# Softmax totals of two heads in four 32-column tiles, and the last feed-forward layer stores its own output

**Profile.** How to read it: one execution, slowest core, us unless ns; L and a number is a source line. 1 busy time by engine, 2 the same in 40 slices (tenths; PEclk the granted TensorE clock), 3 DMA queues, 4 the chain that set the end, 5 groups by cost and what they waited for, 6 DMA issues and landing times. The chain is left out here.

```text
span 3156.8 us, 71255 instructions
## 1 busy us (share of the span) xinstructions
PE 2921.6 (93%) x29442; PEld 1445.3 (46%) x29442; DVE 2231.5 (71%) x2703; ACT 1941.4 (61%) x2643; POOL 504.8 (16%) x569
## 2 busy tenths in 40 slices
PE   5999999999999999999999797899996997989988
PEld 3444444444444444444445355222224665557655
DVE  6888888888878888888878876100006886778866
ACT  5665655656656656556556523799994775247741
POOL 0000000000001000000000010200002773247710
PEclk9999999999999999999999899999998999999999
DMA  2000000000000000000000002111101001000000
GB/s 80 8 2 7 3 2 7 3 2 9 2 7 4 2 7 3 2 2 3 2 2 2 32 1 88 62 28 28 37 19 52 15 8 40 20 14 21 1 1 27
DMA packets 30037, 51.69 MB, mean 16 GB/s; under 512 B 6072, under 2 KB 22539, under 8 KB 28555
## 3 DMA queue, kind: packets, MB, share of 16 engines
q1 hardware_dynamic: 29706, 46.91, 4.7%
HBM read 41.04 MB, written 5.83 MB: 15 GB/s over the span
## 5 line engine op out<-in xcount | busy, mean ns | idle before, releaser
L767 ACT ACTIVATE a_probs<-PS 128x1024 f32<-128x1024 f32 x928 | 949.2, 1024 | 589.2 <-PE PS L521 582.5
L534 PE MATMUL PS<-a_probs,a_V 64*64 64x512 f32 x7424 | 974.3, 590 | 5.8 <-DVE a_heads_outT L954 5.3
L998 DVE TENSOR_TENSOR a_prob_sums<-a_prob_sums,a_probs 128x1024 f32<-128x1024 f32 x512 | 628.4, 1227 | 125.8 <-ACT a_probs L767 102.7
L995 DVE SCALAR_TENSOR_TENSOR a_prob_sums<-a_probs,a_valid,a_prob_sums 128x1024 f32<-128x1024 f32 x384 | 498.5, 1298 | 70.5 <-ACT a_probs L767 60.3
L1816 ACT ACTIVATE c_probs<-PS 128x1024 f32<-128x1024 f32 (+1 forms) x416 | 382.4, 1085 | 8.7 <-PE PS L1735 7.0
L521 PE MATMUL PS<-a_Q_hi,a_K_hi 64*64 64x512 f16 x3712 | 380.5, 381 | 4.4 <-ACT a_probs L767 4.4
L521 PE MATMUL PS<-a_Q_hi,a_K_lo 64*64 64x512 f16 x3712 | 378.1, 377 | 2.9 <-issue 2.9
L521 PE MATMUL PS<-a_Q_lo,a_K_hi 64*64 64x512 f16 x3712 | 378.7, 377 | 1.9 <-issue 1.9
L534 PEld LDWEIGHTS PS<-a_probs,a_V 64*64 64x64 f32 x7424 | 286.8, 133 | 168.5 <-issue 21.0
L67 POOL CAST a_heads_hi<-a_heads_outT 128x512 f16<-128x512 f32 x31 | 49.6, 1601 | 1468.8 <-DVE a_heads_outT L967 1468.8
L521 PEld LDWEIGHTS PS<-a_Q_hi,a_K_hi 64*64 64x64 f16 x3712 | 117.0, 106 | 273.4 <-issue 267.8
(11 more groups left out here) (346 smaller groups left out, 4413.5 us busy)
## 6 DMA issues: line engine op xcount, KB each, us to landing
c_Qop<-q_part SPq DMA_DIRECT2D x96, 64.0 KB, 2.3
c_Kop<-k_part SPq DMA_DIRECT2D x96, 50.0 KB, 2.0
d_raw<-in_l1f_w_dram SPq DMA_DIRECT2D x18, 256.0 KB, 3.2
d_tables<-in_rotary_dram SPq DMA_DIRECT2D x2, 2048.0 KB, 10.7
X<-in_x_dram SPq DMA_DIRECT2D x2, 1024.0 KB, 10.0
out_dram<-X SPq DMA_DIRECT2D x4, 512.0 KB, 3.5
c_cT<-in_ctxT_dram SPq DMA_DIRECT2D x1, 1601.0 KB, 6.5
a_probs<-in_ctx_dram SPq DMA_DIRECT2D x3, 512.0 KB, 5.5
```

Source lines behind the costliest of these rows:

```text
L534: last = nc.tensor.matmul(m.PS[64 * h:64 * h + 64, PVB + g, :], V[e][rows, s, 64 * h:64 * h + 64], probs[n % 4][rows, h * BANK:(h + 1) * B ...
L767: nc.scalar.activation(probs[n % 4][:], m.PS[:, b0:b0 + 2, :].rearrange("p b c -> p (b c)"), ACT.Exp).then_inc(exped, 1)
L995: nc.vector.scalar_tensor_tensor(out=sums, in0=new, scalar=valid[:, s:s + 1], in1=sums, op0=ALU.mult, op1=ALU.add).then_inc(summed, 1)
L998: nc.vector.tensor_tensor(sums, sums, new, ALU.add).then_inc(summed, 1)
```

**Old kernel.**

| what | value |
|---|---|
| time, median of 3 (lowest, highest) | 3161.93 us (3158.17, 3164.2) |
| the profiled execution's own time | 3158.64 us |
| its span | 3156.8 us |
| TensorE matmul busy | 2921.6 us, 93% |
| VectorE busy | 2231.5 us, 71% |
| ScalarE busy | 1941.4 us, 61% |
| TensorE busy tenths in 40 slices | 5999999999999999999999797899996997989988 |
| totals, L544 | 128 records, 618 ns median of one |
| exponential, L767 | 928, 1024 ns each; 589.2 us idle before them, 582.5 of it for the scores |
| sum of probabilities, L998 | 512, 1227 ns each; 125.8 us idle before them, 102.7 of it for ScalarE |
| reciprocal of 128x128, L962 | 128, 950 ns each, 121.5 us |
| cast of 128x512 on VectorE, at 3134.80 us | 0.43 us |
| last stores | 4 of 512 KB |

**Task.**

```python
# _L0_xattn_ref: 16 heads of 64; 2048 queries; keys are 1601 context rows and the 2048 latents
sim = jnp.einsum('bhqd,bhfd->bhqf', q, k)
sim = sim - jax.lax.stop_gradient(jnp.max(sim, axis=-1, keepdims=True))
sim = jnp.where(kv_mask, sim, -jnp.inf)
alphas = jax.nn.softmax(sim, axis=-1)
out = jnp.einsum('bhqf,bhfd->bhqd', alphas, v)
...
# _L1_ffn_ref, twice: shifted windowed attention, then
h = a * jax.nn.gelu(g, approximate=False)
x = x + h @ w2 + b2
...
x = x + jnp.tanh(g_xattn[0]) * _L0_xattn_ref(ctx_1024, mask, _layernorm(x, axis=-1), ...)
x = x + jnp.tanh(g_ffn[0]) * _L0_ffn_ref(_layernorm(x, axis=-1), ...)
x = x + jnp.tanh(g_xattn[1]) * _L1_xattn_ref(_layernorm(x, axis=-1), ctx_1024, ctx_1024, ...)
x = x + jnp.tanh(g_ffn[1]) * _L1_ffn_ref(_layernorm(x, axis=-1), ...)
```

**Change tried.** The total of a chunk becomes four products, of 32 columns of ones by 256 elements, each in its own column tile of the array, where it was two, of 64 columns by 512. The result then holds both heads' sums in 256 columns, each head's two halves in 32 partitions each. Two reciprocals of 128 columns take the place of four, and six copies of 32 partitions by 256 elements on VectorE (`widen`) spread them to the layout of the heads. In the last feed-forward layer VectorE adds gated `Z` and the gated bias to `X` before the chunk's product is done, then adds the gated product to `X` in one operation, and two tiles (256 KB) are stored after each. The block behind the last layer is gone.

```diff
--- before.py
+++ after.py
@@ -270,7 +270,7 @@
         V = [sb(f"V{e}", [P, KT, P]) for e in range(2)]
         probs = [sb(f"probs{i}", [P, 2 * BANK]) for i in range(4)]
         prob_sums = [sb(f"prob_sums{i}", [P, 2 * BANK]) for i in range(2)]
-        ones = sb("ones", [P, AD])
+        ones = sb("ones", [P, 32])
 
         wqkv = [sb(f"w{n}", [P, DK, P]) for n in "qkv"]
         w_hi, w_lo = ([sb(f"w{n}_{part}", [P, DK, P], fp16) for n in "qkv"] for part in ("hi", "lo"))
@@ -307,7 +307,7 @@
         PVB, TOTAL, UNIT = 4, 6, 7
 
 
-        PARTS = 4
+        PARTS, HALF = 2, BANK // 2
 
         MIX_AT = {12: (0, 1), 15: (2, 3), 18: (4, 5), 21: (6, 7)}
 
@@ -320,8 +320,10 @@
 
         SPLIT_AT, FIRST_SPLIT_AT = 104, 2
         LATE_TOTAL_AT, TOTAL_AT = 3, {33: 0, 62: 1, 91: 2}
-        INVERT_AT = {n + 1 + j: (c, j) for n, c in TOTAL_AT.items() for j in range(PARTS + 1)}
-        INVERT_AT.update({LATE_TOTAL_AT + 1 + j: (CHUNKS - 1, j) for j in range(PARTS + 1)})
+        INVERT_AT = {n + 1 + j: (c, j) for n, c in TOTAL_AT.items() for j in range(PARTS + 2)}
+        INVERT_AT.update({LATE_TOTAL_AT + 1 + j: (CHUNKS - 1, j) for j in range(PARTS + 2)})
+
+        WIDENED = 6
 
         LAST_MIX_BANKS = (0, 1, 2, 3, UNIT, PVB, PVB + 1, TOTAL)
 
@@ -348,6 +350,7 @@
         scored, exped, applied, summed = (m.sem(f"a_{n}") for n in ("scored", "exped", "applied", "summed"))
         totalled, inverted, block_out = (m.sem(f"a_{n}") for n in ("totalled", "inverted", "block_out"))
         held = m.sem("a_held")
+        widened = m.sem("a_widened")
         wo_scaled, wo_hi_done, wo_split = (m.sem(f"a_{n}") for n in ("wo_scaled", "wo_hi", "wo_split"))
         heads_hi_done, heads_split, mix_gate_done = (m.sem(f"a_{n}") for n in ("heads_hi", "heads_split", "mix_gate"))
         last_hi, last_split = m.sem("a_last_hi"), m.sem("a_last_split")
@@ -540,9 +543,10 @@
 
                     pe.wait_ge(summed, i * STEPS + (c + 1) * KT)
                     pe.wait_ge(inverted, (i * CHUNKS + c) * PARTS)
-                    for h in range(2):
-                        last = nc.tensor.matmul(m.PS[64 * h:64 * h + 64, TOTAL, :], ones[:],
-                                                prob_sums[c % 2][:, h * BANK:(h + 1) * BANK], start=True, stop=True)
+                    for j in range(4):
+                        last = nc.tensor.matmul(m.PS[32 * j:32 * j + 32, TOTAL, 0:HALF], ones[:],
+                                                prob_sums[c % 2][:, j * HALF:(j + 1) * HALF], start=True, stop=True,
+                                                tile_position=(0, 32 * j))
                     last.then_inc(totalled, 1)
 
                 def mix(i, u, bank):
@@ -961,15 +965,31 @@
                         part = slice(j * P, (j + 1) * P)
                         nc.vector.reciprocal(inverse[:, part], m.PS[:, TOTAL, part]).then_inc(inverted, 1)
                         return
-                    dve.wait_ge(inverted, (i * CHUNKS + (c + 1)) * PARTS)
+                    if j == PARTS:
+                        widen(i, c)
+                        return
+                    dve.wait_ge(widened, (i * CHUNKS + (c + 1)) * WIDENED)
                     dve.wait_ge(block_out, i * CHUNKS + (c + 1))
                     heads = heads_outT[:, c * BANK:(c + 1) * BANK]
                     nc.vector.tensor_tensor(heads, heads, inverse[:], ALU.mult).then_inc(heads_done, 1)
 
+                def widen(i, c):
+
+                    n = (i * CHUNKS + c) * WIDENED
+                    dve.wait_ge(inverted, (i * CHUNKS + (c + 1)) * PARTS)
+                    for h in range(2):
+                        even, odd = slice(64 * h, 64 * h + 32), slice(64 * h + 32, 64 * h + 64)
+                        for rows in (even, odd):
+                            nc.vector.tensor_copy(inverse[rows, HALF:BANK], inverse[odd, 0:HALF]).then_inc(widened, 1)
+                    dve.wait_ge(widened, n + 4)
+                    for h in range(2):
+                        even, odd = slice(64 * h, 64 * h + 32), slice(64 * h + 32, 64 * h + 64)
+                        nc.vector.tensor_copy(inverse[odd, 0:HALF], inverse[even, 0:HALF]).then_inc(widened, 1)
+
                 def scale_half(j):
 
                     part = slice(j * 2 * P, (j + 1) * 2 * P)
-                    dve.wait_ge(inverted, (PAIRS * CHUNKS - 1) * PARTS + 2 * (j + 1))
+                    dve.wait_ge(widened, PAIRS * CHUNKS * WIDENED)
                     dve.wait_ge(block_out, PAIRS * CHUNKS)
                     cols = slice((CHUNKS - 1) * BANK + j * 2 * P, (CHUNKS - 1) * BANK + (j + 1) * 2 * P)
                     heads = heads_outT[:, cols]
@@ -1101,9 +1121,9 @@
                 dve.wait_ge(bounded, 1)
                 pairs(dve, pair)
 
+                for j in range(PARTS + 1):
+                    invert(PAIRS - 1, CHUNKS - 1, j)
                 for half_chunk in range(2):
-                    for j in (2 * half_chunk, 2 * half_chunk + 1):
-                        invert(PAIRS - 1, CHUNKS - 1, j)
                     scale_half(half_chunk)
                 for u, bank in enumerate(LAST_MIX_BANKS):
                     add(PAIRS - 1, u, bank)
@@ -2575,7 +2595,7 @@
         take_lo(nc.vector, self.hT_lo[c % 2][:], self.hT[:], self.hT_hi[c % 2][:]).then_inc(self.s["h_split"], 1)
 
 
-def shifted_ffn(nc, m, name, Z, tn, pw, wm, tables, after_it, l, s):
+def shifted_ffn(nc, m, name, Z, tn, pw, wm, tables, after_it, l, s, out_d=None):
 
     base = l * CH
     with ExitStack() as own:
@@ -2589,6 +2609,10 @@
         out_b = [sb(f"out{i}", [P, BANK]) for i in range(2)]
         if after_it:
             qkv_raw = sb("qkv_raw", [P, DK, 3 * INNER])
+        else:
+            gated_bias, out_gate = sb("gated_bias", [P, 2, D]), sb("out_gate", [P, 1])
+            x_gated, x_ready, out_gate_done, stored = (
+                m.sem(f"f_{n}") for n in ("x_gated", "x_ready", "out_gate", "stored"))
 
         def after(engine, sem, count):
             if count > 0:
@@ -2600,6 +2624,12 @@
                 if after_it:
                     pw.load(sp, qkv_raw, l + 1)
                     load_attention(sp, wm, tables, after_it, s)
+                    return
+                for n in range(2 * CH):
+                    sp.wait_ge(s["biased"], base * 2 + n + 1)
+                    sp.dma_start(out_d[2 * n * P:2 * (n + 1) * P, :].rearrange("(t p) d -> p t d", p=P),
+                                 m.X[:, 2 * n:2 * n + 2, :]).then_inc(stored, 16)
+                sp.wait_ge(stored, 2 * CH * 16)
 
             @block.gpsimd
             def _(pool):
@@ -2696,6 +2726,27 @@
                     take_lo(nc.vector, hidden_lo[c % 2][:, t, :], hidden[t % 2][:],
                             hidden_hi[c % 2][:, t, :]).then_inc(s["hidden_split"], 1)
 
+                def gate_stream(c):
+
+                    x = m.X[:, 4 * c:4 * c + 4, :]
+                    nc.vector.scalar_tensor_tensor(out=x, in0=Z[:, 4 * c:4 * c + 4, :], scalar=m.gate[:, 3:4], in1=x,
+                                                   op0=ALU.mult, op1=ALU.add).then_inc(x_gated, 1)
+                    dve.wait_ge(x_gated, c + 1)
+                    x = m.X[:, 4 * c:4 * c + 4, :].rearrange("p (a t) d -> p a (t d)", a=2)
+                    nc.vector.tensor_tensor(x, x, gated_bias[:].rearrange("p t d -> p (t d)").unsqueeze(1).to_broadcast(
+                        [P, 2, 2 * D]), ALU.add).then_inc(x_ready, 1)
+
+                def store_output(c):
+
+                    gate_stream(c)
+                    for u in range(2):
+                        n = (base + c) * 2 + u
+                        dve.wait_ge(s["down"], n + 1)
+                        dve.wait_ge(x_ready, c + 1)
+                        x = m.X[:, 4 * c + 2 * u:4 * c + 2 * u + 2, :].rearrange("p t d -> p (t d)")
+                        nc.vector.scalar_tensor_tensor(out=x, in0=m.PS[:, DOWN_BANK + u, :], scalar=out_gate[:],
+                                                       in1=x, op0=ALU.mult, op1=ALU.add).then_inc(s["biased"], 1)
+
                 def output(c):
 
                     for u in range(2):
@@ -2711,8 +2762,13 @@
 
                 dve.wait_ge(s["ffn_in"], 48 * (l + 1))
                 nc.vector.tensor_scalar(b1[:, 0, :], b1[:, 0, :], FF_SCALE, None, ALU.mult).then_inc(s["b1_scaled"], 1)
+                if not after_it:
+                    nc.vector.tensor_scalar(out_gate[:], m.gate[:, 3:4], 1 / FF_SCALE ** 2, None, ALU.mult).then_inc(out_gate_done, 1)
+                    nc.vector.tensor_scalar(gated_bias[:], b2[:], m.gate[:, 3:4], None, ALU.mult).then_inc(out_gate_done, 1)
                 tn.stage(dve, l, 1)
                 dve.wait_ge(s["b1_scaled"], l + 1)
+                if not after_it:
+                    dve.wait_ge(out_gate_done, 2)
                 for t in range(LEAD):
                     gate(0, t)
                 for c in range(CH):
@@ -2728,7 +2784,10 @@
                     if c + 2 < CH:
```

(24 more changed lines are left out.)

**Estimate beforehand.** The prediction took TensorE to set the pace in the attention over the context. From 3161.9 us it took 14.4 for the totals and 6.4 for the end, giving 3141 us, 8 times in 10 between 3134 and 3150.

**After the run.** The kernel now needs 0.66% less time.

The kernel took 3142.36 us (median of 6 runs, 3136.66 to 3145.42); before it took 3161.48 us (median of 6, 3158.17 to 3167.92). The ratio is 0.9934, 95% interval 0.9921 to 0.9948: 0.66% faster.

What follows compares the result with a forecast made beforehand.

Steps and rivals of the forecast that it cites:

- Streaming halves if four column tiles run side by side as well as two: First attention's totals on TensorE: each column tile streams half the elements, saving 0.45 us on each of 32 totals, 14.4 us.
- The total lies on the path one for one: Attention over the context: TensorE sets the pace and the totals lie on its path, one total costing 1.14 us.
- VectorE's work comes out even and ends no step: Attention, VectorE: two reciprocals and six copies of 0.25 us replace four reciprocals of 0.95 us, 3.4 us against 3.8.
- The end is 6.4 us shorter: After the last biased output: one 0.69 us operation, then a 256 KB store given 3.9 us, ending at 3150.4 us.
- The operations put ahead fit in idle time: Last feed-forward layer: the two operations that go ahead fit in VectorE's idle 5.89 us.

**Why the prediction was right.**

The kernel was forecast at 3141 us, within 3134 to 3150, and took 3142.36 us. The forecast summed 14.4 us for the totals and 6.4 us for the end, 20.8; measured were 19.1 us between the medians. By its mechanism it was right, but that it came within 1.4 us is in part luck: the two terms as measured are 14.1 and 7.7 us, 21.8 together, and six executions of the kernel after lie between 3136.66 and 3145.42 us.

The main cause of the gain is the time for which the totals hold TensorE, the engine that sets the pace of the first attention. Before, two products of 64 columns by 512, 1.01 us; after, four of 32 columns by 256 side by side, 0.57 us. That is 0.44 us, 32 times 14.1 us. With this half of the change alone the kernel took 3146.03 us against 3162.37, and its trace has the attention 14.2 us shorter. Between other executions the difference is larger: three traces with the old totals have 1666.8, 1668.4 and 1668.8 us for the attention, two with the new ones 1652.6 and 1651.4. What makes the 0.1 to 3.3 us beyond 14.1 stays open.

- *Streaming halves if four column tiles run side by side as well as two.* Right: 0.45 us was taken, 0.44 measured. With four products of the same length that occupy the whole width of the array, so that none can run beside another, a total took 1.93 us and the kernel 3191.61. The Trainium skill, page "TensorEngine Tiling (Array Packing)", section "Key Properties", says that different tiles can load weights and multiply in parallel; this case's traces agree, 0.57 us against 1.93 for eight passes, a factor of 3.4. The same section says that a change of tiling mode drains the engine. The traces fit it: from the product with V to the total 0.99 us pass, where to a score of its own mode 0.86 do, though no run tells this apart from another cause. The change leaves that cost in place.
- *The total lies on the path one for one.* Right, within the spread of executions: between totals of 0.57 and of 1.93 us, 32 times 1.36 us is 43.5; the medians differ by 45.6 us and the attention in the traces by 40.6.
- *VectorE's work comes out even and ends no step.* Right. The six copies that spread the inverse sums were estimated at 0.25 us each and took 0.29, so that 3.8 us of reciprocals became 1.9 of them and 1.8 of copies (1.24 for four, 0.60 for two). With two reciprocals and six copies on VectorE, but TensorE's two products of before, the kernel took 3164.07 us against 3162.37, ratio 1.001.
- *The end is 6.4 us shorter.* The mechanism was right, its size too small: 7.7 us, from 11.0 to 3.3. The mis-sized term is the last store. It was given 3.9 us from the end of the operation in front of it, against 4.4 for the 512 KB store before; it took 2.6 us (3137.71 to 3140.3). The forecast took the 4.4 us for the price of one store and made it somewhat less for half the bytes. But the last of the old stores stood behind three others, issued 1.2 us apart, and together they kept the DMA engines fully busy from 3150 to 3156 us at 338 GB/s; the new one has them to itself, at a busy share of 0.34. How much of the 1.8 us is the smaller size and how much the empty queue was not measured apart. With the end alone the kernel took 3154.09 us against 3162.37, 8.3 less.
- *The operations put ahead fit in idle time.* Right for what was forecast, gated `Z` and the bias added before the product is done: VectorE waits 3.42 us for TensorE behind them, and the way from the layer norm in front of the inner transformer to the last output is 746.4 us after and 746.3 before.
- What the forecast did not have is that stages which the change doesn't touch differ from execution to execution by several us. The profiled execution after the change lost 5.0 us in the LoRA feed-forward, 127.3 us against 122.3: TensorE was busy 5.1 us longer with the same instructions, at a mean granted clock of 0.85 of 2.4 GHz instead of 0.89. Nothing ties it to the change: with the totals changed alone, where the attention ends as in the whole change, the stage took 123.3 us at 0.89, and 124.4 us at 0.87 with the end changed alone, where the attention is the old one. The halves measured alone give 16.3 and 8.3 us, 24.6 together, where the whole gives 19.1; with ratios known to 0.11 to 0.17% either way, 3.5 to 5.4 us each, this doesn't show a loss between them.

**What to carry to other kernels.**

Where TensorE sets the pace, look for short products that fill only some columns and stream full length: a sum over partitions needs few columns of ones, and splitting the moving operand over the column tiles cut it from 1.01 to 0.57 us, at the price of spreading the result again on an engine with slack. Count passes on the pacing engine and multiply by the number of totals; work taken off an engine beside it (two reciprocals of 0.95 us, 32 times) counted for nothing. At the end of a kernel, everything behind the last product is time: put additions that don't need it ahead, and make the last store small and let it find the DMA engines idle, by storing each part when it is ready. The time of a store that stood behind others (4.4 us here) is no price for one that stands alone (2.6 us).

**What the runs showed of the hardware.**

- A total of four f32 products of 32 columns by 256, each in its own column tile, takes 0.57 us up to the next instruction; two of 64 columns by 512 take 1.01; four of 128 columns by 256, which can't run side by side, 1.93.
- A store of 256 KB that found the DMA engines idle landed in 2.1 us. Four of 512 KB issued 1.2 us apart took 3.0 to 4.0, while the DMA engines were fully busy at 338 GB/s. Behind the last operation that is 2.6 against 4.4 us.
- A copy of 32 partitions by 256 takes VectorE 0.29 us, and a reciprocal of 128x128, four times the partitions and half the length, 0.95: 192 copies make 55 us, 64 reciprocals 61.
- After TensorE had been idle for 13 to 15 us its granted clock was 1.2 GHz in all six traces. For the same instructions it was at 2.4 GHz 3 to 5 us after its work began in three of them (the kernel before, the totals changed alone, VectorE's part of the totals changed alone), and some 15 us after in the other three. Which of the two it was didn't settle the time of the stage, as the clock fell again later at different places: with the early rise the stage took 122.3, 123.3 and 124.0 us, with the late one 124.3, 124.4 and 127.3. It goes rather with the mean granted clock of the stage: 122.3 and 123.3 us at 0.89, 124.0 to 124.4 at 0.86 and 0.87, 127.3 at 0.85.
